# Four stacked graph-attention layers on one core: the first three with smaller TensorE steps, and with sums taken as by-products of additions and ScalarE passes

## The chip, the core and the metric

One of the eight cores of a Trainium2 chip runs the whole program. TensorE (PE) multiplies 128x128 stationary tiles with moving columns into PSUM, VectorE (DVE) and ScalarE (ACT) work element by element and read PSUM, GpSimd (POOL) works on SBUF only, and SyncE (SP) issues DMAs. Each engine takes its instructions strictly in program order and waits on semaphores. The metric is the device time in microseconds (us) of one execution.

## The reference

`x` is 128 graphs of 64 nodes with 256 features, `adj` their 0/1 adjacency matrices. Each of four graph layers is added to its input and normalised:

```python
def _layernorm(x, axis=-1, eps=1e-05):
    m = jnp.mean(x, axis=axis, keepdims=True)
    v = jnp.var(x, axis=axis, keepdims=True)
    return (x - m) / jnp.sqrt(v + eps)
...
# layer 0: 8 heads of 32, masked softmax, relu, output weight
attn = softmax(where(adj, q @ k.T / sqrt(32), -inf)); out = relu(attn @ v) @ Wo
# layer 1: additive scores, softmax over axis 1 (the query index), leaky
Wh = h @ W
e = where(adj > 0, leaky((Wh @ a1)[:, :, None] + (Wh @ a2)[:, None, :]), -9e15)
out = leaky(einsum('bij,bjf->bif', softmax(e, axis=1), Wh))
# layer 2: bilinear scores, elu
h = x @ W.T + b
scores = where(adj == 0, -inf, einsum('bmj,bnj->bmn', h @ attn, h))
out = elu(softmax(scores) @ h)
# layer 3: three rounds of additive attention, layernorm, gelu feed-forward, layernorm
x1 = layernorm(x + agg, g1, beta1); x = layernorm(x1 + gelu(x1 @ W1 + b1) @ W2 + b2, g2, beta2)
...
x = _layernorm(x + _L0(x, adj)); x = _layernorm(x + _L1(x, adj))
x = _layernorm(x + _L2(x, adj)); x = _layernorm(x + _L3(x, adj))
```

Everything is float32.

## The kernel before

The 8192 rows (graph times node) are cut into 16 batches of 512 rows: eight graphs, held as four tiles of 128 rows by 256 features (`xf(i)`). There are six passes over the 16 batches: layer 0 (`l0_*` functions, one for each engine), layer 1 (`l1_*`), layer 2 (`l2_*`), then the three rounds of layer 3 (`ly_*`, l = 0, 1, 2), the last of them followed by a final normalisation (`tail_*`). The text calls the first three the **first stage**, and the rounds round 0, 1 and 2.

The order of the instructions is written by a program: every step of every function has a due time (`START`, `PERIOD`, `DUE`), and for each engine the steps of all passes and batches are merged by due time. In the first stage layer 0 of batch i+2, layer 1 of batch i+1 and layer 2 of batch i are interleaved, so that one batch period holds one piece of each. The three rounds follow and share engines' queues with the end of the stage before.

Float32 products are made from two rounded halves: ScalarE copies a PSUM bank to a rounded tile (`act_hi`), VectorE subtracts it to get the rest (`dve_lo`), and `split3` (L279 to L281) multiplies three times. So a product that is turned for the next product goes PE, ScalarE, VectorE, PE. All eight PSUM banks are assigned by hand: 0 to 4 to layer 0, 5 to transposes, masks and scores of layers 1 and 2, 6 and 7 to their products.

Steps that the change and the prediction speak of:

- Layer 0, PE: `k` and `q` products (L279 to L281, 128x512), scores (L617), transposes of the weights (L624), product with the values in two halves (L637), output product.
- Layer 1, PE: input transposes (L504), `wh` (128x258), mask as four products with a block-diagonal mask `mbd` (L808, made by GpSimd), column scores (L810), product of a block-diagonal weight tile `pbd` with `wh` (L819). VectorE: maximum, subtraction, sum, reciprocal, two scalings into `pbd` (L872 to L886). ScalarE: one Exp over all four tiles.
- Layer 2, PE: transposes (L958), `h` for all features (12 products of 512 columns), `ha` from it with the product of two weights (12 more, from `prep_tensor`, L468), mask (L974), scores (L982), eight transposes that bring `h` back to rows (L991), product (L941), which is made of 64x64 tiles.
- Normalisation, `dve_stats` (L518, L523): after the sum `u` of a layer is stored, VectorE reads each of its four tiles once more for the row statistics, joins them, adds eps; GpSimd takes the power -0.5 (L529); VectorE makes the shift (L533); ScalarE applies both (L539).

## Time and profile before

| | |
|---|---|
| three runs, median (lowest to highest) | 1991.38 us (1986.87 to 1991.83) |
| the profiled execution, its own time | 1990.21 us |
| its span, first to last instruction | 1988.4 us |
| PE busy, weight loads (overlapped) | 1847.8 us (93%), 1600.9 us (81%) |
| VectorE busy | 1609.4 us (81%) |
| ScalarE busy | 1246.7 us (63%) |
| GpSimd busy | 667.7 us (34%) |

The busy shares are means over stages that differ. A PE that is shown as busy is not PE at its peak, since the shown durations of matmuls overlap: in the rows, what one instruction costs is the distance from its start to the start of the next.

### The profile page before, as it was taken

The numbers are of one execution on the slowest core, as the hardware profiler recorded it, in microseconds if no ns is written. First come the engines' busy times: TensorE is split into PE (matmuls) and PEld (weight loads), VectorE is DVE, ScalarE is ACT, GpSimd is POOL, SyncE is SP. The second block draws the span as 40 slices with busy tenths as digits, with TensorE's granted clock in tenths as the row PEclk, the third lists the DMA queues.
The fourth block names the chain that finished last, engine by engine and source line by source line (L and its number), as shares of the span: only waits on it lengthen the run. The fifth ranks groups of instructions, "written<-read, shape, count | busy, mean of one in ns | idle before, by whom it ended". The sixth has DMA issues, their size and how long they took to land.

```text
span 1988.4 us, 42382 instructions
## 1 busy us (share of the span) xinstructions
PE 1847.8 (93%) x16304; PEld 1600.9 (81%) x16304; DVE 1609.4 (81%) x4504; ACT 1246.7 (63%) x2143; POOL 667.7 (34%) x505
## 2 busy tenths in 40 slices
PE   6889999999999749999999999999999999999996
PEld 5677778777777528888888888888888888888885
DVE  1477788778777567988888889888888899999986
ACT  1356766666666536666666666666666667667764
POOL 1013323332332133333333333333333344444431
PEclk7899999999999869999999999999999999999998
DMA  4111112111211024222222222222222222233221
GB/s 138 49 52 47 47 46 65 42 47 36 60 36 33 30 72 125 80 70 70 70 70 70 80 88 80 70 70 69 65 66 70 80 71 80 82 89 91 78 64 64
DMA packets 147961, 134.74 MB, mean 68 GB/s; under 512 B 40240, under 2 KB 143664, under 8 KB 147632
## 3 DMA queue, kind: packets, MB, share of 16 engines
q1 hardware_dynamic: 147760, 132.04, 22.9%
q8 instruction: 129, 2.11, 0.5%
q14 instruction: 72, 0.59, 0.1%
HBM read 90.07 MB, written 33.55 MB: 62 GB/s over the span
## 4 chain that ended last, share of the span: by engine, by line
PE 73%; ACT 11%; DVE 8%; issue 5%; POOL 2%; DMA 1%; SPq 0%; ACTq 0%; POOLq 0%; DVEq 0%
PE bank L279 20%; PE bank L281 19%; PE bank L280 19%; PE bank L941 3%; PE bank L504 3%; PE bank L637 2%; PE bank L819 2%; ACT xr L539 1%; ACT ur L539 1%; POOL n_rstd L529 1%; PE bank L624 1%; DVE ws_l L1244 1%; DVE n_stat L518 1%; ACT bank L1161 1%; ACT ws_h L1168 1%
## 5 line engine op out<-in xcount | busy, mean ns | idle before, releaser
L279 PE MATMUL bank<-f_h,ws_h 128*128 128x256 f32 (+1 forms) x1664 | 487.4, 293 | 18.2 <-ACT junk L835 14.8
L1161 ACT ACTIVATE bank<-bank,ffb 128x512 f32<-128x512 f32 x384 | 253.8, 661 | 366.3 <-PE bank L281 365.0
L281 PE MATMUL bank<-f_h,ws_l 128*128 128x256 f32 (+1 forms) x1664 | 479.2, 288 | 0.0
L280 PE MATMUL bank<-f_l,ws_h 128*128 128x256 f32 (+1 forms) x1664 | 479.1, 288 | 0.0
L1244 DVE TENSOR_TENSOR ws_l<-bank,ws_h 128x512 fp32r<-128x512 f32 x384 | 262.3, 686 | 103.4 <-ACT ws_h L1168 102.1
L279 PEld LDWEIGHTS bank<-f_h,ws_h 128*128 128x128 f32 x1664 | 312.4, 188 | 39.8 <-DVE f_l L511 19.3
L280 PEld LDWEIGHTS bank<-f_l,ws_h 128*128 128x128 f32 x1664 | 313.4, 188 | 16.0
L279 PE MATMUL bank<-xt_h,f_h 128*128 128x512 f32 x768 | 314.5, 409 | 6.8 <-DVE ws_l L1244 3.2
L281 PEld LDWEIGHTS bank<-f_h,ws_l 128*128 128x128 f32 x1664 | 312.8, 188 | 5.6
L280 PE MATMUL bank<-xt_l,f_h 128*128 128x512 f32 x768 | 301.2, 392 | 0.0
L281 PE MATMUL bank<-xt_h,f_l 128*128 128x512 f32 x768 | 299.7, 390 | 0.0
L529 POOL TENSOR_TENSOR n_rstd<-n_ve,mhalf 128x4 f32<-128x4 f32 x160 | 175.1, 1097 | 364.6 <-DVE n_ve L525 363.1
L1168 ACT ACTIVATE ws_h<-bank 128x512 fp32r<-128x512 f32 x384 | 229.2, 597 | 30.1 <-ACT bank L1161 0.7
L1298 POOL TENSOR_TENSOR big<-ur,row 128x1024 f32<-128x1024 f32 x48 | 114.8, 2391 | 354.3 <-DVE big L1254 197.2
L279 PEld LDWEIGHTS bank<-xt_h,f_h 128*128 128x128 f32 x768 | 144.2, 188 | 48.2 <-DVE ws_l L1244 15.2
L281 PEld LDWEIGHTS bank<-xt_h,f_l 128*128 128x128 f32 x768 | 144.4, 188 | 33.0
L280 PEld LDWEIGHTS bank<-xt_l,f_h 128*128 128x128 f32 x768 | 144.5, 188 | 17.3
L539 ACT ACTIVATE ur<-ur,n_nb,n_rstd 128x256 f32<-128x256 f32 x276 | 146.9, 591 | 16.6 <-DVE n_nb L533 16.6
L1301 POOL TENSOR_TENSOR big<-big,row 128x1024 f32<-128x1024 f32 x48 | 115.7, 2410 | 3.7
L511 DVE TENSOR_TENSOR xt_l<-bank,xt_h 128x512 fp32r<-128x512 f32 x128 | 83.4, 682 | 29.8 <-ACT xt_h L508 29.8
L745 POOL TENSOR_SCALAR negm<-adjf 128x256 fp32r<-128x256 f32 x16 | 17.3, 1083 | 248.7 <-PE bank L982 248.4
L518 DVE BATCH_NORM_STATS2 n_stat<-ur 128x6 f32<-128x256 f32 x276 | 99.1, 412 | 0.0
(183 smaller groups left out, 3881.7 us busy)
## 6 DMA issues: line engine op xcount, KB each, us to landing
xr<-xs SPq DMA_DIRECT2D x48, 512.0 KB, 3.9
big<-xs SPq DMA_DIRECT2D x192, 128.0 KB, 3.5
stage<-w SPq DMA_DIRECT2D x18, 512.0 KB, 5.0
adji<-adj_in SPq DMA_DIRECT2D x64, 128.0 KB, 3.9
...
```

The source lines that it names most:

```text
L279: pe.matmul(out_ap, lh, rh, start=first and start, stop=False, skip_group_check=True)
L280: pe.matmul(out_ap, lh, rl, start=False, stop=False, skip_group_check=True)
L281: return pe.matmul(out_ap, ll, rh, start=False, stop=last, skip_group_check=True)
L511: return dve.tensor_tensor(lo[:, k, :], bank[:, b, :], f32(hi[:, k, :]), ALU.subtract)
L518: dve.bn_stats(nm.stat[:, t, :], src[:, t, :]).then_inc(nm.st.sem, 1)
L529: pool.tensor_tensor(nm.rstd[i % 2][:, :], nm.ve[:, :], mhalf[:, :], ALU.pow).then_inc(nm.root.sem, 1)
L539: act.activation(dst[:, t, :], src[:, t, :], ACT.Identity, bias=nm.nb[i % 2][:, t:t + 1], scale=nm.rstd[i % 2][:, t:t + 1]).then_inc(nm.z. ...
L1161: act.activation(bank[:, 4 + f % 2, :], bank[:, 4 + f % 2, :], ACT.Gelu, bias=ffb[:, l * FC + f:l * FC + f + 1]).then_inc(ly["gelu"].sem, 1)
L1168: act.activation(gh[:, m % GSLOTS, :], bank[:, 4 + f % 2, :], ACT.Copy).then_inc(ly["g_hi"].sem, 1)
L1244: dve.tensor_tensor(gl[:, m % GSLOTS, :], bank[:, 4 + f % 2, :], f32(gh[:, m % GSLOTS, :]), ALU.subtract).then_inc(ly["g_lo"].sem, 1)
L1298: pool.tensor_tensor(hb, ur[i % 2][:, :, :], rows4(RL * l + R_G1), ALU.mult).then_inc(ly["hb"].sem, 1)
L1301: pool.tensor_tensor(hb, hb, rows4(RL * l + R_B1), ALU.add).then_inc(ly["hb"].sem, 1)
```

## The change: which passes move, and how the products are cut

- **Layer 1.** The mask is added by two products with the plain mask `negm`, which layers 0 and 2 use too, and no longer by four with `mbd`; GpSimd no longer makes `mbd`. The product with `wh` is eight 64x64-tile products on the compact weights and no longer four 128x128 ones on `pbd`. Inputs are transposed by halves, as layer 2 does.
- **Layer 2.** `ha` is made straight from x with a product of three weights, prepared once at the start by a second set of products; terms that are the same for a whole row of scores fall out in the softmax. The scores use x^T, which ScalarE copies unrounded. `h` is made once, by rows (24 products of 256 columns), and VectorE adds the bias as it copies it out; the eight transposes go.
- **Softmax of layers 1 and 2.** The maximum is negated as it is taken, and ScalarE makes Exp of each of the four tiles with it as the bias, with the row sum as a second output. VectorE's subtraction and sum go.
- **Normalisation of layers 0, 1, 2 and of the tail.** The addition that makes `u` runs tile by tile with the row sum as a second output; VectorE makes the mean; ScalarE squares the difference from the mean of each tile with the row sum as a second output (`act_squares`); VectorE makes the variance. The statistics passes go there; the normalisations inside the rounds keep them. In layer 1 GpSimd's addition comes ahead of VectorE's, not behind it.
- **Layer 0.** The product with the values waits once for all four copies and no longer twice for two each.
- **The order.** All tables are new, and START has a time for each batch.

```diff
-START = (0.00, 0.00, 0.00, 686.46, 1091.16, 1484.32)
-PERIOD = (37.42, 37.42, 37.42, 25.30, 25.62, 26.35)
+START = (
...
-            for i2 in range(KC):
+            for j in range(KC):
                 for o in range(KC):
-                    ins = pe.matmul(bank[:, 0, i2 * D:(i2 + 1) * D], m[:, 0, o, i2 * P:(i2 + 1) * P], m[:, 1, o, :],
-                                    start=(o == 0), stop=(o == KC - 1))
-            ins.then_inc(mixed, 1)
+                    pe.matmul(bank[:, 0, j * D:(j + 1) * D], m[:, 1, o, j * P:(j + 1) * P], m[:, 0, o, :],
+                              start=(o == 0), stop=(o == KC - 1))
             for j in range(KC):
                 for o in range(KC):
                     ins = pe.matmul(bank[:, 1, j:j + 1], m[:, 1, o, j * P:(j + 1) * P], col[:, C_LB + o:C_LB + o + 1],
                                     start=(o == 0), stop=(o == KC - 1))
+            ins.then_inc(mixed, 1)
+            yield
+            pe.wait_ge(turned, 2)
+            for i2 in range(KC):
+                for j in range(KC):
+                    ins = pe.matmul(bank[:, 3, i2 * D:(i2 + 1) * D], mix_t[:, j * D + i2 * P:j * D + (i2 + 1) * P], m[:, 0, j, :],
+                                    start=(j == 0), stop=(j == KC - 1))
+            ins.then_inc(mixed, 1)
+            for o in range(KC):
+                for j in range(KC):
+                    ins = pe.matmul(bank[:, 2, 511 - KC + o:512 - KC + o], m[:, 0, j, o * P:(o + 1) * P], mcol[:, j:j + 1],
+                                    start=(j == 0), stop=(j == KC - 1))
             ins.then_inc(w_pe, 1)
...
+        def dve_mean(dve, nm, i, done):
+
+            dve.wait_ge(*done)
+            if i:
+                dve.wait_ge(*nm.shift.at(i - 1, 1))
+            dve.tensor_scalar(nm.mv[:, :, 0], nm.stat[:, :, 0], -1.0 / D, None, ALU.mult).then_inc(nm.mean.sem, 1)
+
+        def act_squares(act, nm, i, src, out):
+
+            act.wait_ge(*nm.mean.at(i, 1))
+            for t in range(TT):
+                act.activation(out[:, t, :], src[:, t, :], ACT.Square, bias=nm.mv[:, t, 0:1], accum_out=nm.mv[:, t, 1:2]).then_inc(nm.av.sem, 1)
+                if t % 2 and t < TT - 1:
+                    yield
+
+        def dve_variance(dve, nm, i):
+            dve.wait_ge(*nm.av.at(i, TT))
+            dve.tensor_scalar(nm.ve[:, :], nm.mv[:, :, 1], 1.0 / D, EPS, ALU.mult, ALU.add).then_inc(nm.ready.sem, 1)
...
-                dve.tensor_tensor(u[:, 2 * h:2 * h + 2, :], u[:, 2 * h:2 * h + 2, :],
-                                  bank[:, 2 + h, :].rearrange("p (t d) -> p t d", t=2), ALU.add).then_inc(l0["u"].sem, 1)
-            yield
-            yield from dve_stats(dve, n0, i, u, lambda t: l0["u"].at(i, t // 2 + 1))
-            yield
-            dve_shift(dve, n0, i)
+                if i and h == 0:
+                    dve.wait_ge(*n0.mean.at(i - 1, 1))
+                for t in (2 * h, 2 * h + 1):
+                    ins = dve.scalar_tensor_tensor(out=u[:, t, :], in0=bank[:, 2 + h, (t % 2) * D:(t % 2 + 1) * D], scalar=1.0, in1=u[:, t, :],
+                                                   op0=ALU.mult, op1=ALU.add, accum_out=n0.stat[:, t, 0:1])
+                ins.then_inc(l0["u"].sem, 1)
+            dve_mean(dve, n0, i, l0["u"].at(i, 2))
+            yield
+            dve_variance(dve, n0, i)
+            yield
+            dve_shift(dve, n0, i, 1.0)
...
-            for t in range(TT):
-                pe.matmul(bank[:, 5, t * N:(t + 1) * N], mbd[i % 2][:, t, :], eye_r[:, :], start=(t == 0), stop=False, skip_group_check=True)
             pe.wait_ge(*l1["eyes"].at(i, 1))
             pe.matmul(bank[:, 5, 0:TT * N], blocks[:, :], eyes[:, :, :].rearrange("p t j -> p (t j)"),
-                      start=False, stop=True, skip_group_check=True).then_inc(l1["e_ps"].sem, 1)
-            yield
-            pe.wait_ge(*l1["p_norm"].at(i, 2))
+                      start=True, stop=False, skip_group_check=True)
+            for q in range(2):
+                ins = pe.matmul(bank[:, 5, q * P:(q + 1) * P], negm[i % 3][:, 2 * q:2 * q + 2, :].rearrange("p t j -> p (t j)"), ident_r[:, :],
+                                start=False, stop=(q == 1), skip_group_check=True)
+            ins.then_inc(l1["e_ps"].sem, 1)
+            yield
+            pe.wait_ge(*l1["p_norm"].at(i, 1))
             pe.wait_ge(*l1["wh_sb"].at(i, 2))
             pe.wait_ge(*l1["s_sb"].at(i, 2))
             if i:
-                pe.wait_ge(*l2["ha_sb"].at(i - 1, 2))
-            for t in range(TT):
-                ins = pe.matmul(bank[:, 6 + t // 2, (t % 2) * D:(t % 2 + 1) * D], pbd[:, t, :], wh[:, t, :], start=True, stop=True)
-                if t % 2:
-                    ins.then_inc(l1["agg_ps"].sem, 1)
+                pe.wait_ge(*l2["hr_sb"].at(i - 1, 2))
+            for q in range(2):
+                for b in range(2):
+                    for t2 in range(2):
+                        c = 2 * q + b
+                        s = slice(t2 * N, (t2 + 1) * N)
+                        ins = pe.matmul(bank[b * N:(b + 1) * N, 6 + t2, q * D:(q + 1) * D], en[0][s, c, :], wh[s, c, :], start=True, stop=True)
+            ins.then_inc(l1["agg_ps"].sem, 1)
...
-            act.wait_ge(*l1["e_sub"].at(i, 1))
-            act.activation(en[0][:, :, :], en[0][:, :, :], ACT.Exp).then_inc(l1["e_exp"].sem, 1)
+            act.wait_ge(*l1["e_max"].at(i, 1))
+            for c in range(TT):
+                ins = act.activation(en[0][:, c, :], en[0][:, c, :], ACT.Exp, bias=emx1[:, c:c + 1], accum_out=esm1[:, c:c + 1])
+            ins.then_inc(l1["e_exp"].sem, 1)
...
-            dve.tensor_reduce(emx1[:, :], e[:, :, :], AX_X, ALU.max).then_inc(l1["e_max"].sem, 1)
-            dve.wait_ge(*l1["e_max"].at(i, 1))
-            dve.tensor_tensor(e[:, :, :], e[:, :, :], spread(emx1[:, :]), ALU.subtract).then_inc(l1["e_sub"].sem, 1)
+            dve.tensor_reduce(emx1[:, :], e[:, :, :], AX_X, ALU.max, negate=True).then_inc(l1["e_max"].sem, 1)
             yield
             dve.wait_ge(*l1["e_exp"].at(i, 1))
-            dve.tensor_reduce(esm1[:, :], e[:, :, :], AX_X, ALU.add).then_inc(l1["e_sum"].sem, 1)
-            yield
-            dve.wait_ge(*l1["e_sum"].at(i, 1))
             dve.reciprocal(esm1[:, :], esm1[:, :]).then_inc(l1["e_inv"].sem, 1)
             dve.wait_ge(*l1["e_inv"].at(i, 1))
-            if i:
-                dve.wait_ge(*l1["agg_ps"].at(i - 1, 2))
-            for b in range(2):
-                s = slice(b * N, (b + 1) * N)
-                dve.tensor_tensor(pbd[s, :, s], e[s, :, :], esm1[s, :].unsqueeze(2).to_broadcast([N, TT, N]), ALU.mult).then_inc(l1["p_norm"].sem, 1)
+            dve.tensor_tensor(e[:, :, :], e[:, :, :], spread(esm1[:, :]), ALU.mult).then_inc(l1["p_norm"].sem, 1)
...
-            for w, done in ((W2T, "h_ps"), (W2M, "ha_ps")):
-                yield
-                if w == W2M:
-                    pe.wait_ge(*l2["h_sb"].at(i, 2))
-                else:
-                    pe.wait_ge(*l2["xt_lo"].at(i, 2))
-                    pe.wait_ge(*(l1["wh_sb"].at(i + 1, 2) if i < G - 1 else l2["ex"].at(i - 1, 4)))
-                for o in range(KC):
+                pe_xt_by_half(pe, xf(i), 5, k).then_inc(l2["xt_ps"].sem, 1)
+            yield
+            pe.wait_ge(*l2["xt_lo"].at(i, 2))
+            pe.wait_ge(*(l1["wh_sb"].at(i + 1, 2) if i < G - 1 else l2["ex"].at(i - 1, 4)))
+            for o in range(KC):
+                for k in range(KC):
+                    ins = split3(pe, bank[:, 6 + o, :], ws_h[:, W2M, k, o * P:(o + 1) * P], ws_l[:, W2M, k, o * P:(o + 1) * P],
+                                 xth2[:, k, :], xtl2[:, k, :], k == 0, k == KC - 1)
+                ins.then_inc(l2["ha_ps"].sem, 1)
+            for q in range(2):
+                yield
+                pe.wait_ge(*l2["ha_sb"].at(i, q + 1))
+                for b in range(2):
+                    c = slice((2 * q + b) * P, (2 * q + b + 1) * P)
                     for k in range(KC):
-                        ins = split3(pe, bank[:, 6 + o, :], ws_h[:, w, k, o * P:(o + 1) * P], ws_l[:, w, k, o * P:(o + 1) * P],
-                                     xth2[:, k, :], xtl2[:, k, :], k == 0, k == KC - 1)
-                    ins.then_inc(l2[done].sem, 1)
+                        ins = split3(pe, bank[:, 6 + q, b * D:(b + 1) * D], xth2[:, k, c], xtl2[:, k, c],
+                                     ws_h[:, W2T, k, :], ws_l[:, W2T, k, :], k == 0, k == KC - 1, start=(b == 0))
+                ins.then_inc(l2["hr_ps"].sem, 1)
...
-                        ins = pe.matmul(bank[b * N:(b + 1) * N, 5, t * N:(t + 1) * N], ha_t[:, k, s], h_t[:, k, s],
+                        ins = pe.matmul(bank[b * N:(b + 1) * N, 5, t * N:(t + 1) * N], ha_t[:, k, s], x_t[:, k, s],
...
-            if i < G - 1:
-                pe.wait_ge(*l1["t"].at(i + 1, 2))
-            for q in range(2):
-                for b in range(2):
-                    for o in range(KC):
-                        ins = pe.transpose(bank[:, 6 + q, b * D + o * P:b * D + (o + 1) * P], h_t[:, o, (2 * q + b) * P:(2 * q + b + 1) * P], ident[:, :])
-            ins.then_inc(l2["hr_ps"].sem, 1)
-            yield
...
+                act.activation(x_t[:, k, :], bank[:, 5, :], ACT.Copy)
                 act_hi(act, xth2, 5, k).then_inc(l2["xt_hi"].sem, 1)
-            for o in range(KC):
-                yield
-                act.wait_ge(*l2["h_ps"].at(i, o + 1))
-                if i:
-                    act.wait_ge(*a2["e_ps"].at(i - 1, 1))
-                    act.wait_ge(*l2["hr_ps"].at(i - 1, 1))
-                else:
-                    act.wait_ge(c_in, 16)
-                act.activation(h_t[:, o, :], bank[:, 6 + o, :], ACT.Identity, bias=col[:, C_LB + o:C_LB + o + 1]).then_inc(l2["h_sb"].sem, 1)
...
-            act_exp(act, a2, i, en[1])
...
+            for t in range(TT):
+                ins = act.activation(en[1][:, t, :], bank[:, 5, t * N:(t + 1) * N], ACT.Exp, bias=emx2[:, t:t + 1], accum_out=esm2[:, t:t + 1])
+            ins.then_inc(a2["e_exp"].sem, 1)
```

GpSimd's part, the tail and the other layers follow the same pattern.

**PE, first stage, around `wh` of layer 1.** `xr`/`ur` are the inputs of the batches (L504 transposes for layers 0 and 1, L958 for layer 2), `wx_h` the weight of layer 1, `f_h` and `xt_h` the turned inputs; each row of L279 stands for the three products of `split3`, and "..." for repeats of it. Before:

```order
L607 MATMUL bank<-negm,ident_r 128x512 x4
L504 MATMUL bank<-ident,xr 128x128 x4
L617 MATMUL bank<-big 64x64 x64
L958 MATMUL bank<-ident,xr 128x2x64 x4
L279 MATMUL bank<-wx_h,f_h 128x258
...
L504 MATMUL bank<-ident,ur 128x128 x4
L958 MATMUL bank<-ident,xr 128x2x64 x4
L279 MATMUL bank<-wx_h,f_h 128x258
...
L279 MATMUL bank<-f_h,ws_h 128x512
```

and of the change (L300 is `split3`, L669 and L679 are masks and scores of layer 0, L540 and L547 the transposes, L686 those of the weights of layer 0):

```order
L669 MATMUL bank<-negm,ident_r 128x512 x4
L679 MATMUL bank<-big 64x64 x64
L547 MATMUL bank<-ident,ur 128x2x64 x4
L540 MATMUL bank<-ident,xr 128x128 x4
L547 MATMUL bank<-ident,ur 128x2x64 x4
L300 MATMUL bank<-xt_h,ws_h 128x512
...
L300 MATMUL bank<-wx_h,f_h 128x258
...
L300 MATMUL bank<-xt_h,ws_h 128x512
...
L547 MATMUL bank<-ident,xr 128x2x64 x4
L300 MATMUL bank<-wx_h,f_h 128x258
```

The masks and scores of layer 0 now stand ahead of both transposes of layer 1, which have only one other set of transposes between them, and a `q` product stands on each side of the first half of `wh`.

**ScalarE, first stage, the stretch that begins behind the copies of layer 0's normalised output.** `ur1` is the batch of layer 0, `ur0` that of layer 1; L581 are the squares, L601 the application, L551 rounded copies, L733 the copies of layer 0's values. Of the change:

```order
205 L581 ACTIVATE sq,n0_mv<-ur1,n0_mv 128x256 x4
206 L733 ACTIVATE big<-bank 128x512 x2
207 L581 ACTIVATE junk,n1_mv<-ur0,n1_mv 128x256 x2
208 L551 ACTIVATE xt_h0<-bank 128x512
209 L601 ACTIVATE ur1<-ur1,n0_nb1,n0_rstd1 128x256 x4
210 L581 ACTIVATE junk,n1_mv<-ur0,n1_mv 128x256 x2
211 L551 ACTIVATE f1_h<-bank 128x512
```

and before (L539 the application, L673 the values, L508 the rounded copies):

```order
144 L539 ACTIVATE ur0<-ur0,n0_nb0,n0_rstd0 128x256 x4
145 L673 ACTIVATE big<-bank 128x512 x2
146 L508 ACTIVATE f1_h<-bank 128x512
147 L539 ACTIVATE xr2<-xr2,n1_nb1,n1_rstd1 128x256 x2
148 L508 ACTIVATE xt_h0<-bank 128x512
```

Eight passes of 256 columns have come in between the copies and applications, and the last two of them stand ahead of the rounded copy that layer 1's second transposes need.

**PE, the start of the program.** L468 (now L491) is the first product of the layer 2 weights, L502 the second, L482 (L518) products with raw weights that the rounds need. Before:

```order
L468 MATMUL bank<-stage 128x256 x4
L473 MATMUL bank<-col,stage 128x1 x4
L482 MATMUL bank<-col,stage 128x1 x48
L279 MATMUL bank<-xt_h,ws_h 128x512
L280 MATMUL bank<-xt_l,ws_h 128x512
```

and of the change:

```order
L491 MATMUL bank<-stage 128x256 x4
L495 MATMUL bank<-col,stage 128x1 x4
L300 MATMUL bank<-xt_h,ws_h 128x512
...
L502 MATMUL bank<-stage,row 128x256 x4
L507 MATMUL bank<-mcol,stage 128x1 x4
L518 MATMUL bank<-col,stage 128x1 x48
```

One half of the first `k` product has moved ahead, and a second set of products stands ahead of the 48.

## Rows read from the trace of the kernel before

**Rows 1.** Busy us by stretch: PE, PEld, DVE, ACT, POOL; then PE clock, DMA.

```profile
300.00:400.00 100.00, 93.74 (x1266) 78.81 (x1265) 80.15 (x191) 68.09 (x134) 33.94 (x24) 1.00 0.18 53
1600.00:1800.00 200.00, 198.96 (x1351) 174.82 (x1349) 194.00 (x602) 139.65 (x231) 86.41 (x63) 1.00 0.31 88
```

**Rows 2.** Chain of waits, layer 1's product in two batches: start, us, what.

```profile
340.49 1.96 PE bank L819 x8
...
652.52 1.99 PE bank L819 x8
```

**Rows 3.** PE's waits, 200 to 650 us: in total, times, longest.

```profile
PE bank L279 <- ACT junk L835: 12.1, 13, 1.0
PE bank L279 <- ACT big L667: 8.2, 12, 0.7
```

**Rows 4.** Timeline of PE in one batch period: start, shown duration, instruction.

```profile
301.54 1.97 PE L819 MATMUL bank<-junk,pbd 128*128 128x256 f32 x8
303.15 0.47 PE L974 MATMUL bank<-negm,ident_r 128*128 128x256 f32 x1
...
305.56 1.04 PE L991 MATMUL bank<-ident,row 128*128 128x128 f32 x8
306.53 1.10 PE L637 MATMUL bank<-big 64*32 64x64 f32 x64
...
309.07 1.09 PE L941 MATMUL bank<-row,pts 64*64 64x256 f32 x16
310.10 0.50 PE L279 MATMUL bank<-xt_h,ws_h 128*128 128x512 f32 x1
310.44 0.39 PE L280 MATMUL bank<-xt_l,ws_h 128*128 128x512 f32 x1
...
311.59 0.28 PE L279 MATMUL bank<-ws_h,xt_h 128*128 128x256 f32 x1
...
314.42 0.40 PE L279 MATMUL bank<-xt_h,ws_h 128*128 128x512 f32 x1
...
315.59 0.39 PE L281 MATMUL bank<-xt_h,ws_l 128*128 128x512 f32 x1
```

**Rows 5.** Timeline of ScalarE: passes of 256 columns, a rounded copy.

```profile
310.23 0.47 ACT L1034 ACTIVATE row<-bank,esm 128x256 f32<-128x256 f32 x1
...
312.74 0.52 ACT L1035 ACTIVATE u2b<-bank,esm 128x256 f32<-128x256 f32 x1
...
323.74 0.58 ACT L508 ACTIVATE xt_h<-bank 128x512 fp32r<-128x512 f32 x1
```

**Rows 6.** Timeline of VectorE: statistics, a subtraction, multiply with sum.

```profile
311.04 1.40 DVE L518 BATCH_NORM_STATS2 n_stat<-ur 128x6 f32<-128x256 f32 x4
...
324.35 0.69 DVE L511 TENSOR_TENSOR xt_l<-bank,xt_h 128x512 fp32r<-128x512 f32 x1 [0.77 <-ACT xt_h L508]
...
711.25 0.42 DVE L1188 CUSTOM_DVE_ANT_0 junk<-xr,row 128x256 f32<-128x256 f32 x1
711.60 0.08 DVE L1188 DVE_READ_ACCUMULATOR2_ANT ssi<- 128x1 f32 x1
```

**Rows 7.** Chain of waits, start of the program: start, us, what.

```profile
22.40 3.33 PE bank L468 x8
```

**Rows 8.** Chain of waits at the end of the first stage.

```profile
713.51 0.79 PE bank L279
...
719.56 0.50 PE bank L279
```

**Rows 9.** Timeline of GpSimd: one multiplication in each batch of the rounds.

```profile
807.13 2.42 POOL L1298 TENSOR_TENSOR big<-ur,row 128x1024 f32<-128x1024 f32 x1 [14.34 <-DVE u2b L1254]
...
1435.31 2.38 POOL L1298 TENSOR_TENSOR big<-ur,row 128x1024 f32<-128x1024 f32 x1 [0.15 <-DVE big L1254]
...
1619.34 2.39 POOL L1298 TENSOR_TENSOR big<-ur,row 128x1024 f32<-128x1024 f32 x1 [3.47 <-DVE u2b L1254]
...
1875.40 2.39 POOL L1298 TENSOR_TENSOR big<-ur,row 128x1024 f32<-128x1024 f32 x1 [3.47 <-DVE u2b L1254]
```

277 lines of the change are left out of this document (161 added, 116 removed), and 48 rows, old and new, of tables (DUE, START).

## The prediction

> **What bounds the kernel now.** I read the busy shares by stretch first, then, for the stretches that differ, PE's waits, the chain of waits, and the timelines of single engines.
>
> In the first stage (batches of layers 0 to 2 interleaved) PE is busy for 93.7 of 100 us, VectorE for 80.2, ScalarE for 68.1 [rows 1]. One product of layer 1 returns every (652.52 - 340.49) / 8 = 39.0 us [rows 2]: that is the batch period, and 15 of them make up most of the stage. Between 200 and 650 us, 11.5 periods, PE's two largest waits are for the copy of `wh` (12.1 us) and for a copy of a `k` half (8.2 us) [rows 3]: 20.3 / 11.5 = 1.8 us a period. Both are round trips PE to ScalarE to PE with too little other PE work between. So PE's own work sets the period, and these waits come on top; VectorE and ScalarE have room.
>
> In the rounds of layer 3 the multiplication on GpSimd marks the batches: (1435.31 - 807.13) / 25 = 25.13 us a batch in rounds 0 and 1, (1875.40 - 1619.34) / 10 = 25.61 in the middle of round 2, and (1619.34 - 1435.31) / 7 = 26.29 at the passage from round 1 to round 2 [rows 9]. In round 2 VectorE is busy for 194 of 200 us beside a PE at 199 [rows 1]: the tail's work lies there, and VectorE is nearly the bound.
>
> **The change, part by part: PE in the first stage.** Costs are distances from start to start.
>
> - Layer 1's product: 303.15 - 301.54 = 1.61 us now; the 64x64 form that replaces it is that of layer 2's product, 310.10 - 309.07 = 1.03 [rows 4]. That is -0.58.
> - The eight transposes of `h`: 306.53 - 305.56 = 0.97 go [rows 4].
> - `h` by rows: 24 products took 314.42 - 311.59 = 2.83 us, and 512-column products follow each other at (315.59 - 314.42) / 5 = 0.234, so twelve take 2.81 [rows 4]: +0.02.
> - The masks: two products for four, with the same columns in all. At 0.12 each, as a transpose, they save 0.24; by columns nothing. I take -0.1.
> - The change of tile shape: the product behind layer 2's starts its successor after 310.44 - 310.10 = 0.34 where 0.234 is usual [rows 4], so about 0.1 for one more such product.
>
> The Trainium skill says against this step, under TensorEngine Tiling (Array Packing), Key Properties, that a change of tiling mode drains TensorE. The row agrees that there is a cost and sizes it: 0.1 us. With no drain the sum would be 0.1 x 16 = 1.6 us better.
>
> Together 0.58 + 0.97 - 0.02 + 0.1 - 0.1 = 1.5 us less PE work a period.
>
> **The waits.** In the new order a `q` product and a transpose stand between the halves of `wh`, and other products between the `k` halves, so I let both old waits go: -1.8. Two new ones appear. Layer 1's second transposes now have four other transposes (0.49 us) ahead of them, not 1.6 us of masks and more; they need a ScalarE copy (0.58 us, [rows 5]) and a VectorE subtraction (0.69, [rows 6]) of the first ones: at least 1.27 - 0.49 = 0.8 us, and 1.5 if the two squares ahead of that copy are late. I take 1.1. Behind it the second `q` product and layer 2's transposes wait for ScalarE, whose queue is dense there: 0 to 1.5, I take 0.8. Period: 39.0 - 1.5 - 1.8 + 1.9 = 37.6 us; fifteen periods give -21.
>
> **ScalarE and VectorE in the first stage.** ScalarE is busy 0.681 x 39.0 = 26.6 us a period. Twelve squares come in. A pass of 256 columns with one pointer operand repeats every (312.74 - 310.23) / 7 = 0.36 us [rows 5]. No row shows a ScalarE sum output; the nearest, VectorE's, is a second instruction of 0.08 us that is hidden from the outside (711.25 to 711.60: 0.35 for both) [rows 6]. Lower bound 0.36, upper 0.47 + 0.2 if nothing overlaps; I take 0.44, so 5.3 us. Eight Exp of 64 columns for two of 256: at 0.44 each as an upper value, less about 0.8, +2.7. The copies of x^T stand for those of `h`. Sum 34.6 of 37.6 us: 92%. It fits, without much room. VectorE loses twelve statistics passes at 0.33 each (four in 1.40 us with overlap, [rows 6]), their joins and four softmax passes, and gets three means: about 31.3 less 6. It is off the path in either case. GpSimd loses the `mbd` masks; nothing waits for that.
>
> **The start.** The second set of weight products is of the same form as the first, 3.33 us at that clock [rows 7], and with a copy on ScalarE ahead of it and the same weight preparation behind it, it is in series with the 48 products that close PE's queue. The half `k` product that moved ahead gives its own time back. +4.5, between 2 and 8.
>
> **The end of the first stage.** PE starves there: the last batch runs its chain alone. `h` and its copy leave it, 719.56 - 713.51 = 6.05 us [rows 8], but `ha` then runs with PE just as cold (+2.5), and `h` by rows stands ahead of the scores (+2.8). Each normalisation puts four squares, a mean and one more hand-off (2.4 us) where statistics took 1.8: +0.6, three times; layer 1's addition in the new order costs 1.2. VectorE reaches round 0's first sum earlier, since the statistics of the last batch no longer stand ahead of it: about -3. The product of layer 1 gives -0.6. Sum -1.5, between -6 and +4: both ends by leaving out either side.
>
> **The rounds.** Rounds 0 and 1 keep their operations. The excess at the passage to round 2 is 7 x (26.29 - 25.13) = 8.1 us; the new order brings round 2's first steps in earlier, and I give back 5 of it (0 to 8). In round 2 the tail takes a statistics pass off VectorE (1.4 us and joins, against one mean), so its batches should fall to the 25.13 of the others: at most 0.48 x 14 = 6.7, I take 6. ScalarE, 139.7 of 200 us there [rows 1], has room for four squares. At the very end the longer normalisation costs 1.
>
> Sum: -21 + 4.5 - 1.5 - 5 - 6 + 1 = -28 us from the profiled execution's own 1990.2 (span 1988.4 and 1.8 around it): 1962. The median of the runs is 1.2 us above that execution, less than the terms are certain by.
>
> **The rivals.**
>
> - *ScalarE becomes the bound.* With squares at 0.67 and Exp at 0.5 it would have 26.6 + 8.0 + 3.2 = 37.8 us of work a period, and with waits in its own queue 39. Then the first stage gains nothing: 4.5 - 1.5 - 5 - 6 + 1 = -7, 1983. For it speaks that it waits in order for three engines; against it, that sums hide their cost on VectorE.
> - The Trainium skill, ScalarE: Activation LUTs, Rules for kernel authors, tells authors to give additions, products and maxima to VectorE, not to ScalarE. Followed here, it would expect this first rival. The trace so far shows equal costs: 0.33 us for a statistics pass, 0.36 for a ScalarE pass.
> - *All new waits are covered.* Then the period is 39.0 - 1.5 - 1.8 + 0.5 = 36.2, fifteen give -42, the whole -49: 1941. For it: the longer order distances; against: the 0.8 us round trip has nothing to cover it.
> - *The work is saved but waits grow back, and the rounds keep their periods.* PE has 6% of idle time in the first stage whatever stands in the order; a period of 38.5 with the start's cost and no gain in the rounds leaves about -4: 1986.
> - *Slower.* The ScalarE instruction with a sum output drains the engine. Twenty such a period, at x us each, make 26.6 - 0.8 + 20x. The other terms give back 7, so the whole passes 1990 plus 6 when the period rises by 13 / 15 = 0.9 to 39.9: x = 0.70 us. At 0.75 the period is 40.8, 15 x 1.8 - 7 = +20: 2010. The nearest rows (0.36 to 0.47 for the pass, 0.08 for the read) are well under that.
>
> **How the numbers follow.** About 0.3%, 6 us, is what a measurement of this kernel can tell from no change. Forecast 0.50 (own range 1952 to 1974), ScalarE bound 0.17, all covered 0.13, waits grow back 0.12, slower 0.08. Faster: 0.50 + 0.17 + 0.13 = 0.80; same 0.12; slower 0.08. The range leaves out the slower case, half of the fourth and half of the third: 1944 to 1988.
>
> **What would show it.** Layer 1's product every 37.6 us; PE's waits for `wh` and `k` gone, a new one of about 1 us a period for layer 1's second transposes; ScalarE busy near 90% in the first stage, VectorE near 67%; a ScalarE square repeating every 0.44 us or so; the first mask of layer 0 about 4 us later; GpSimd's multiplication every 25.1 us in round 2 too. A ScalarE that is busy for 97% or more, squares of 0.6 us, or a first stage with PE's waits over 4 us a period would prove me wrong.

## The result, and the profile after

Median of five runs: 1978.03 us (1976.97 to 1981.78) after the change, 1988.77 us (1986.87 to 1991.83) before. The ratio is 0.9946, 95% interval 0.9932 to 0.9961: faster by 0.54%, 10.7 us where 28 were forecast. The profiled execution of the changed kernel (1981.78, span 1980.0) is the longest of its five; other kernels below have the same first stage and show its usual length.

Busy time by stretch, with the columns and stretches of [rows 1]:

```profile
300.00:400.00 100.00, 90.91 (x1432) 74.90 (x1431) 64.04 (x166) 86.07 (x240) 24.48 (x19) 1.00 0.22 59
1600.00:1800.00 200.00, 197.37 (x1328) 171.95 (x1326) 185.51 (x587) 149.37 (x291) 79.78 (x64) 1.00 0.31 89
```

In the first stage VectorE (third) went from 80 to 64 and ScalarE (fourth) from 68 to 86, as forecast. In round 2 VectorE went from 194.0 to 185.5, and yet TensorE went down, from 198.96 to 197.37: there it waits more with a less busy VectorE. This line holds the error of the forecast.

Timeline of TensorE, layer 1's product eight batches apart (for [rows 2]), and TensorE's waits from 200 to 650 us (for [rows 3]):

```profile
344.92 0.66 PE L887 MATMUL bank<-junk,en 64*64 64x256 f32 x7
...
643.55 1.09 PE L887 MATMUL bank<-junk,en 64*64 64x256 f32 x16 [1.15 <-DVE row L1121]
```

```profile
PE bank L547 <- DVE f_l L554: 13.6, 12, 1.5
PE bank L300 <- ACT u2b L1098: 11.0, 10, 2.2
PE bank L547 <- ACT xr L601: 5.9, 13, 0.7
PE bank L547 <- ACT ur L601: 3.4, 8, 0.6
```

The period is (643.55 - 344.92) / 8 = 37.3 us, forecast 37.6. Both old waits have left the top of the list; the new ones are those forecast: layer 1's second transposes (L547 for `f_l`), about 1.1 us a period, and layer 2's exponentials (`u2b`), 0.9. A third wait, for ScalarE's applied rows (L601), takes 0.8 a period; it took 0.4 before (L539 there).

Timeline of ScalarE, squares with a sum and the read of the sum:

```profile
313.12 0.51 ACT L581 ACTIVATE sq<-xr,n_mv 128x256 f32<-128x256 f32 x1 [0.47 <-DVE n_mv L575]
313.53 0.19 ACT L581 ACTIVATION_READ_ACCUMULATOR sq<-xr,n_mv 128x1 f32 x1
313.62 0.49 ACT L581 ACTIVATE sq<-xr,n_mv 128x256 f32<-128x256 f32 x1
```

A square repeats after 0.50 us, where I took 0.44: the read of the sum is not hidden here as it is on VectorE.

Timeline of GpSimd, the multiplication of [rows 9] for the same four batches (2, 27, 34 and 44 of 48):

```profile
792.28 2.40 POOL L1366 TENSOR_TENSOR big<-ur,row 128x1024 f32<-128x1024 f32 x1 [13.30 <-DVE u2b L1322]
...
1421.61 2.41 POOL L1366 TENSOR_TENSOR big<-ur,row 128x1024 f32<-128x1024 f32 x1 [14.19 <-DVE big L1322]
...
1604.51 2.38 POOL L1366 TENSOR_TENSOR big<-ur,row 128x1024 f32<-128x1024 f32 x1
...
1865.16 2.38 POOL L1366 TENSOR_TENSOR big<-ur,row 128x1024 f32<-128x1024 f32 x1
```

Against before the changed kernel is ahead by 14.9, 13.7, 14.8 and 10.2 us. Rounds 0 and 1 take 25.17 us a batch (25.13), the passage 182.9 for seven batches (184.0), and the middle of round 2 takes (1865.16 - 1604.51) / 10 = 26.07 where it took 25.61. Round 2 gives 4.6 us back in ten batches; I had it gaining.

### The profile page after: what moved, and what is told of

It reads as the page before. It is cut to its first block, busy times and chain, and to the rows that moved or that the text cites. A ratio compares the mean times of both kernels' runs of the same rounds, so it can differ in the third digit from the quotient of the medians.

```text
span 1980.0 us, 43417 instructions
## 1 busy us (share of the span) xinstructions
PE 1821.3 (92%) x16480; PEld 1569.7 (79%) x16480; DVE 1505.5 (76%) x4391; ACT 1377.4 (70%) x2880; POOL 605.3 (31%) x473
## 4 chain that ended last, share of the span: by engine, by line
PE 73%; ACT 13%; DVE 8%; issue 4%; DMA 1%; POOL 1%; SPq 0%; ACTq 0%; POOLq 0%; DVEq 0%
PE bank L300 21%; PE bank L302 19%; PE bank L301 19%; PE bank L1009 2%; PE bank L540 2%; ACT xr L601 2%; ACT ur L601 1%; ACT junk L581 1%; ACT sq L581 1%; PE bank L547 1%; PE bank L697 1%; PE bank L686 1%; ACT u2b L1098 1%; ACT f_h L551 1%; PE bank L1167 1%
## 5 line engine op out<-in xcount | busy, mean ns | idle before, releaser
L300 PE MATMUL bank<-f_h,ws_h 128*128 128x256 f32 (+1 forms) x1600 | 460.7, 288 | 6.3 <-DVE f_l L554 5.4
L302 PE MATMUL bank<-f_h,ws_l 128*128 128x256 f32 (+1 forms) x1600 | 454.2, 284 | 0.0
L301 PE MATMUL bank<-f_l,ws_h 128*128 128x256 f32 (+1 forms) x1600 | 453.9, 284 | 0.0
L1312 DVE TENSOR_TENSOR ws_l<-bank,ws_h 128x512 fp32r<-128x512 f32 x384 | 263.0, 685 | 117.1 <-ACT ws_h L1237 116.8
L591 POOL TENSOR_TENSOR n_rstd<-n_ve,mhalf 128x4 f32<-128x4 f32 x160 | 163.6, 1023 | 533.9 <-DVE n_ve L587 444.6
L300 PE MATMUL bank<-xt_h,f_h 128*128 128x512 f32 x768 | 317.0, 413 | 7.8 <-DVE xt_l L554 4.2
L300 PEld LDWEIGHTS bank<-f_h,ws_h 128*128 128x128 f32 x1600 | 300.6, 188 | 28.1 <-DVE f_l L554 12.8
L301 PEld LDWEIGHTS bank<-f_l,ws_h 128*128 128x128 f32 x1600 | 301.6, 189 | 13.5
L302 PEld LDWEIGHTS bank<-f_h,ws_l 128*128 128x128 f32 x1600 | 301.0, 188 | 2.9
L300 PEld LDWEIGHTS bank<-xt_h,f_h 128*128 128x128 f32 x768 | 144.3, 188 | 48.5 <-issue 10.8
L601 ACT ACTIVATE ur<-ur,n_nb,n_rstd 128x256 f32<-128x256 f32 x276 | 146.3, 600 | 2.2 <-DVE n_nb L595 2.1
L540 PE MATMUL bank<-ident,ur 128*128 128x128 f32 x440 | 67.8, 279 | 29.0 <-ACT ur L601 14.0
L1257 DVE CUSTOM_DVE_ANT_0 junk<-xr,row,col 128x256 f32<-128x256 f32 x192 | 87.5, 493 | 0.0
```

The source lines that it names most:

```text
L300: pe.matmul(out_ap, lh, rh, start=first and start, stop=False, skip_group_check=True)
L301: pe.matmul(out_ap, lh, rl, start=False, stop=False, skip_group_check=True)
L302: return pe.matmul(out_ap, ll, rh, start=False, stop=last, skip_group_check=True)
L540: ins = pe.transpose(bank[:, b, t * P:(t + 1) * P], src[:, t, k * P:(k + 1) * P], ident[:, :])
L591: pool.tensor_tensor(nm.rstd[i % 2][:, :], nm.ve[:, :], mhalf[:, :], ALU.pow).then_inc(nm.root.sem, 1)
L601: act.activation(dst[:, t, :], src[:, t, :], ACT.Identity, bias=nm.nb[i % 2][:, t:t + 1], scale=nm.rstd[i % 2][:, t:t + 1]).then_inc(nm.z. ...
```

## The experiments

Times are medians; ratios are against the kernel before on the same chip, whose median was 1988.77 to 1990.46 in the five series. "Period" is GpSimd's multiplication from batch 34 to 44, divided by ten; "passage" is batch 27 to 34.

| kernel | order of round 2 | tail | period | passage | us | ratio (95%) |
|---|---|---|---|---|---|---|
| before | old | old | 25.61 | 184.0 | 1988.77 | 1 |
| changed | new | new | 26.07 | 182.9 | 1978.03 | 0.9946 (0.9932 to 0.9961) |
| e2 | new | old | 26.84 | 185.3 | 1988.42 | 0.9993 (0.9983 to 1.0002) |
| e6 | old | new | 25.29 | 194.0 | 1982.77 | 0.9963 (0.9948 to 0.9978) |
| e11 | old, sooner | new | 25.24 | 195.0 | 1984.40 | 0.9970 (0.9958 to 0.9981) |
| e12 | old, later | new | 25.25 | 203.6 | 1992.37 | 1.0012 (1.0003 to 1.0021) |
| e5 | rounds 0 and 1's | new | 29.46 | 179.3 | 2014.45 | 1.0124 (1.0109 to 1.0140) |
| e1 | new, rows first | new | 25.99 | 184.2 | 1979.76 | 0.9946 (0.9932 to 0.9961) |
| e7 | e1, 4 us sooner | new | 25.97 | 185.6 | 1979.51 | 0.9949 (0.9937 to 0.9962) |
| e9 | e1, Exp later | new | 25.99 | 183.2 | 1979.31 | 0.9943 (0.9930 to 0.9955) |
| e10 | e9, applied rows later | new | 26.32 | 183.6 | 1983.28 | 0.9968 (0.9955 to 0.9980) |
| e13 | new, leaky later | new | 25.76 | 182.3 | 1977.99 | 0.9934 (0.9922 to 0.9947) |
| e14 | e1 and e13 | new | 25.45 | 184.1 | 1974.18 | 0.9913 (0.9898 to 0.9928) |
| e15 | e1, GpSimd sooner | new | 25.46 | 182.4 | 1973.53 | 0.9918 (0.9905 to 0.9932) |

**e1: the value rows first on SyncE.** The changed kernel's timelines of SyncE's queue and of TensorE in one batch of round 2:

```profile
1753.75 0.36 SPq L1403 DMA_DIRECT2D big<-xs  x1
1754.21 2.53 SPq L1392 DMA_DIRECT2D big<-xs  x4
```

```profile
1761.59 1.09 PE L1009 MATMUL bank<-big,pts 64*64 64x256 f32 x16 [1.19 <-issue]
```

L1403 loads the tail's `x3` and waits for the addition of the batch before; the value rows (L1392) stand behind it, though what they themselves wait for is long done. They take some 4 us to land, and the products that need them start at 1761.59, late by 1.19.

```diff
-        (-44.49, -44.39, 17.87, 67.96),
+        (-44.49, -44.39, 17.87, 69.20),
```

> One due time of SyncE in round 2 is changed, 67.96 to 69.20, so that the load of the tail's x3 rows stands behind, not ahead of, the load of the value rows two batches later. Theory A (SyncE's queue): in round 2 the value rows are issued only after the tail's addition of the batch before, because the x3 load ahead of them waits for it; they land about when the 64x64 aggregation products ask (issue 1754.2 to 1756.7, products at 1761.6 after a wait of 1.2 us). With the rows first these waits go, the batch period in round 2 falls from 26.07 to about 25.65, and 14 of them give -5 us against the changed kernel: about 1973. Theory B (ScalarE's four squares in the tail make the round slower): nothing changes, 1977 to 1979, period 26.0 to 26.1.

1979.76 us, period 25.99. The rows are now issued 10 us earlier (1743.75, x3 at 1753.28) and the wait is gone, but the period stays: something else is behind it. Theory A explains a wait, not the period.

**e2: the old tail in the new order.**

```diff
-            for t in range(TT):
-                ins = dve.scalar_tensor_tensor(out=u2[:, t, :], in0=u2[:, t, :], scalar=1.0, in1=x3[:, t, :],
-                                               op0=ALU.mult, op1=ALU.add, accum_out=n2.stat[:, t, 0:1])
...
+            dve.tensor_tensor(u2, u2, x3, ALU.add).then_inc(ly["u3"].sem, 1)
+            yield
+            yield from dve_stats(dve, n2, G + i, u2, lambda t: ly["u3"].at(i, 1))
...
-            yield from act_squares(act, n2, G + i, u2, sq)
```

> The tail of round 2 alone goes back: plain addition, row statistics on VectorE, no squares on ScalarE; all due times stay as in the changed kernel. Theory A (SyncE's queue): the value rows are as late as before, so the period in round 2 stays at 25.9 to 26.2 and the whole at 1976 to 1981. Theory B (the squares): the period goes back to 25.6 and the whole to about 1972.

1988.42 us, period 26.84: slower than either theory allowed. The squares are no cause of the loss, they are worth 0.78 us a batch here, 10.4 us in all, and the new order costs 26.84 - 25.61 = 1.23 a batch. What round 2 loses comes from its order; e6 tests that from the other side.

**e3: layer 0's value products in halves.** In the first batches TensorE stops three times, for 1.7, 2.0 and 1.3 us (at 149, 192 and 231 us), in the middle of groups that wait for nothing that the profile shows. The first of these stops in the changed kernel:

```profile
149.04 0.21 PE L697 MATMUL bank<-big 64*32 64x64 f32 x1 [1.69 <-issue]
```

```diff
-        (0.00, 4.45, 6.87, 11.00, 16.11, 27.89, 33.40, 34.80, 38.00, 38.69, 50.91, 51.92, 56.85, 57.28, 62.61, 66.61, 68.02),
+        (0.00, 4.45, 6.87, 11.00, 16.11, 27.89, 33.40, 34.80, 38.00, 38.69, 50.91, 51.92, 56.85, 57.28, 59.85, 62.61, 66.61, 68.02),
...
-                    for r in range(RG):
+                        for r in (2 * half, 2 * half + 1):
```

> Layer 0's probability by value products are issued in two halves again, the first half a group of 12 row products earlier; no instruction is added. Theory C (fetch of instructions): in batches 1 to 4 TensorE stops for 1.7, 2.0 and 1.3 us in the middle of groups that wait for nothing, behind the 64 small products in one piece, each time while a 16 KB instruction packet is under way; with the burst cut in half these stops go, -4 to -5 us: about 1974. Rival: the stops come from a transfer that meets the packet, not from the burst; they stay, or move to other batches, 1977 to 1980.

1979.58 us (0.9947, 0.9932 to 0.9962): no gain. The three stops go, and a new one of 1.2 us comes earlier, among the value products at 80 us; layer 1's fourth product comes 114.4 us after the first (115.9 to 120.8 in the kernels without this edit), but the period rises from 37.3 to 37.9. That packets of instructions cause the stops is not shown. The rise has a cause that the timeline shows. The value products in one piece, in the changed kernel:

```profile
380.44 1.48 PE L697 MATMUL bank<-big 64*32 64x64 f32 x128
381.85 0.50 PE L300 MATMUL bank<-xt_h,ws_h 128*128 128x512 f32 x1
```

One piece takes 1.41 us; each half takes 1.03 in e3 and took 1.03 before. So splitting costs 0.65 us a period, and the changed kernel had gained as much by not splitting, which the prediction did not price.

**e4 and e8: the statistics of layers 0 to 2 back on VectorE,** behind the addition (e4, shown), or where the join of the squares stood (e8).

```diff
-            dve_mean(dve, n0, i, l0["u"].at(i, 2))
+            for _ in dve_stats(dve, n0, i, u, lambda t: l0["u"].at(i, 2)):
+                pass
             yield
-            dve_variance(dve, n0, i)
             yield
-            dve_shift(dve, n0, i, 1.0)
+            dve_shift(dve, n0, i)
...
-            yield from act_squares(act, n0, i, xf(i), sq)
+            yield
```

> In layers 0 to 2 the row statistics go back to VectorE (statistics passes right behind the addition, no sums from the additions, no squares on ScalarE); the smaller TensorE steps, the order and the tail of round 2 stay. Theory D: ScalarE, 86 to 90% busy there, is what the new TensorE waits go back to (0.6 us for layer 0's applied rows and 0.9 us for layer 2's exponentials a period), so without the squares (12 x 0.50 us a period) the period falls from 37.2 to about 36.4, -12 us: about 1966. Rival: the statistics passes (about 2.2 us for each normalisation with their joins) stand in VectorE's queue ahead of the subtractions that the transposes wait for, so the period rises to 38 or more: 1990. Equal effects of both: 1975 to 1981.

> As the run with the statistics of layers 0 to 2 back on VectorE, but each block of statistics passes stands where the join of the squares stood, later in VectorE's queue, not right behind the addition. Theory H (what the squares save in the first stage is VectorE's queue, in which the passes delay the subtractions for TensorE, whatever the busy share): some of the +30 us goes, as the passes stand behind those subtractions, but the normalisation itself is later; 1990 to 2005. Rival (the first stage suffers from the place alone): it comes back to 1978 to 1985.

2009.85 us (1.0100, 1.0083 to 1.0117) and 1994.16 (1.0019, 1.0010 to 1.0028); periods of the first stage 39.1 and 38.4. TensorE's waits of e4, 200 to 650 us, and its busy time:

```profile
PE bank L300 <- DVE f_l L554: 15.9, 11, 1.5
PE bank L547 <- DVE f_l L554: 12.2, 12, 1.4
```

```profile
300.00:400.00 100.00, 89.85 (x1291) 75.26 (x1291) 70.78 (x177) 68.08 (x165) 24.58 (x19) 0.98 0.18 52
```

ScalarE falls to 68% and VectorE is only at 71%, but TensorE's products (L300) wait 15.9 us for VectorE's `f_l`, where the changed kernel has 1.5. Theory D falls: in this order a dense ScalarE costs less than the statistics in VectorE's queue, and the squares are worth 16 to 32 us. H's time holds: with the passes later in the queue (e8) half comes back. Its mechanism is not shown: e8 still waits 25.8 + 3.9 us for `f_l`, as much as e4's 12.2 + 15.9, and what went are waits for `u2b` (12.1 to 1.9) and for layer 1's addition on VectorE (L957, 10.0 to under 0.3). Both wait about twice as long for `f_l` as the changed kernel (13.6 + 1.5). A part of e8's period is its clock: granted 0.95 to 0.98 in the stretches of 100 us from 200 to 600 us, where the changed kernel has 0.98 to 1.00.

**e5: one order for all rounds; e6: the order of before with the new tail.** Below, the batches' starts and TensorE's due times in round 2: those of the changed kernel, of e5 and of e6; the other engines' change likewise. For e5 the tail stands 8.5 later; for e6 its steps stand beside the places of the old ones.

```diff
-    (1497.23, 1522.50, 1547.77, 1573.04, ...
-        (0.00, 17.89, 24.21, 42.70, 43.38, 46.65, 48.05, 51.09, ...
...
+    (1490.45, 1515.90, 1541.35, 1566.80, ...
+        (0.00, 21.35, 30.09, 46.84, 47.27, 51.12, 53.93, 56.39, ...
...
+    (1473.81, 1500.16, 1526.51, 1552.86, ...
+        (-0.24, 20.75, 53.38, 71.36, 72.10, 75.27, 79.29, 79.97, ...
```

> Round 2 takes the due times of rounds 0 and 1 (its batches start 25.45 apart, straight behind round 1's); the tail's steps are 8.5 later, its x3 load stands behind the value rows. Theory E (the order of round 2): the changed kernel's own order for round 2 costs both the passage (7 batches in 182.9 where 7 x 25.17 = 176.2 would be usual) and the period (26.06); without it the passage costs 178 and the period 25.5, so 14 x 0.5 + 5 = 12 us less: 1966. Rival F (the tail's steps, wherever they stand, cost VectorE's and ScalarE's queues about 0.9 us a batch): the period stays at 26, only the passage gains: 1973. Against both: the last batch's end gets longer by up to 8 us, since the longer lag of rounds 0 and 1 holds to the end.

2014.45 us: the passage falls to 179.3 as theory E has it, but the period rises to 29.46, and TensorE waits 14.3 us in 200 for `xt_l`. That order has no place for the tail; nothing on E and F follows.

> Round 2 takes the order of the kernel before (its due times and its distance of 26.35), with the new tail: sums from the additions, squares on ScalarE behind the copies of x^T, where it waited for 3.8 us before. Theory E: old order with old tail had a period of 25.61, new order with old tail 26.84, new order with new tail 26.06; so the new tail is worth -0.78 and the new order costs +1.23. If the two add up the period would be 24.8, which TensorE's work (25.1 a batch) does not allow: 25.15 to 25.3, that is 14 x 0.8 = 11 us less than the changed kernel, 1966 to 1968. Rival F (the new tail needs the new order): 26 or more, 1978 or slower.

Period 25.29: theory E in the period. Round 2 of e6, with the columns of [rows 1], 1640 to 1840 us:

```profile
1640.00:1840.00 200.00, 200.00 (x1367) 176.43 (x1366) 191.95 (x614) 158.03 (x301) 83.29 (x64) 1.00 0.30 87
```

TensorE has no idle time left. But the passage rises to 194.0 and takes most of it back, 1982.77 in all.

**e11 and e12: e6 with the rounds at another distance; e7: e1 likewise.**

```diff
-    START[5] = (1473.81, 1500.16, ...
+    START[5] = (1470.81, 1497.16, ...
+    START[5] = (1478.81, 1505.16, ...
```

> Round 2 in the order of the kernel before with the new tail, all its steps 3.0 sooner against round 1. In round 2 nothing changes: period 25.3. Only the passage moves, which took 194.0 where the kernel before took 184.0. Theory K (the planned distance leaves a hole): it shrinks by 3, 1980. Rival L (round 2's attention steps stand in VectorE's queue ahead of lower parts that TensorE needs): sooner is worse, 1985 to 1992.

> The same with all steps of round 2 5.0 later than in the run with the old order. Theory K: the hole grows by 5, 1987. Rival L: the steps meet others in the queues, the passage comes back to 184 to 188, and with the period of 25.3 the whole is 1973 to 1977.

> The changed kernel with the value rows ahead of the x3 load, and all steps of round 2 due 4.0 earlier against those of round 1. Theory G (the passage's hole is a matter of the distance between the rounds): the passage falls from 182.9 to 184.2 to about 179, -4 us: 1973. Rival: round 2's first steps then stand in the queues ahead of steps of round 1 that TensorE needs, and the waits only move: 1976 to 1980.

Passages of 195.0, 203.6 and 185.6 us. Later is worse by 9.6, so L falls; sooner is no better, so K and G do not hold either. What bounds the passage stays open.

**e9 and e10: ScalarE's order in round 2,** the Exp (e9), and the applied rows as well (e10).

```diff
-        (12.45, 20.77, 41.37, 41.39, 44.15, 44.71, 48.23, 49.03, ...
+        (12.90, 20.77, 41.37, 41.39, 44.15, 44.71, 48.23, 49.03, ...
+        (12.90, 20.77, 42.35, 42.38, 44.15, 44.71, 48.23, 49.03, ...
```

> The changed kernel with the value rows ahead of the x3 load, and in round 2 ScalarE's layer-3 Exp (due 12.45, now 12.90) one place later: behind the copy of a Gelu's result, not between the Gelu and that copy. Theory J (ScalarE's queue): the Exp and its table load, 1.3 + 0.4 us, hold that copy back, and VectorE's lower part and TensorE's second product wait for it; the period in round 2 falls from 25.99 to 25.7 or less, -4 us or more: 1974 to 1975. Rival: the waits move to the next copy, since the loads of tables take the same time wherever they stand: 25.95 to 26.05, 1978 to 1980.

> As the run with the Exp behind the copy, and the four applied rows of layer 3's first normalisation (due 41.37 and 41.39, now 42.35 and 42.38) also behind the copy of a Gelu's result instead of ahead of it. Theory J: the copy and the lower part come 2 us earlier, the transposes 0.6 us later; the period falls a little more, to 25.4 to 25.6, 1971 to 1973. Rival: the transposes of x wait for the applied rows, so the 0.6 us come back as a wait of TensorE there, and the period is that of the run without this step, or up to 0.4 longer.

25.99 and 26.32: theory J falls, but e10 is a hint. Applied rows behind one copy more (0.60 us) cost 0.33 a batch, and TensorE's transposes wait 0.26 a batch for them: they are on the path that closes the period. What else lies on it, the chain of work in round 2 of e1 shows, 1606 to 1866 us:

```profile
by line: PE bank L300 18.3%; PE bank L301 16.1%; PE bank L302 16.1%; DVE en L1279 8.2%; DVE ur L1296 5.9%; DVE n_stat L561 5.0%; DVE ws_l L1312 4.9%; PE bank L1009 3.9%; PE bank L540 3.4%; issue 3.3%; ACT bank L1230 2.6%; ACT ws_h L1237 2.3
```

Behind TensorE's products the largest share is one VectorE step, L1279, about 2.1 us in each of the ten batches.

**e13, e14 and e15: VectorE beside GpSimd.** L1279 is layer 3's leaky step. Round 2 of the changed kernel, timelines of GpSimd and of VectorE:

```profile
1662.89 2.41 POOL L1369 TENSOR_TENSOR big<-big,row 128x1024 f32<-128x1024 f32 x1
```

```profile
1663.34 0.41 DVE L1277 TENSOR_TENSOR en<-bank,ssi 128x256 f32<-128x256 f32 x1
1663.78 1.80 DVE L1279 SCALAR_TENSOR_TENSOR en<-en 128x256 f32<-128x256 f32 x1
```

The leaky step (L1279), both inputs in SBUF, starts while GpSimd adds and ends 0.28 us after it; the step ahead of it, with one input in PSUM, takes its 0.41 beside the same addition. Groups by line, first rounds 0 and 1, then round 2 (busy, mean ns):

```profile
L1279 DVE SCALAR_TENSOR_TENSOR en<-en 128x256 f32<-128x256 f32 x25 | 10.6, 425 | 0.9
```

```profile
L1279 DVE SCALAR_TENSOR_TENSOR en<-en 128x256 f32<-128x256 f32 x10 | 18.5, 1845 | 0.3
```

In the kernel before the same step takes 424 to 425 ns in all rounds. The Trainium skill (SBUF — State Buffer, Who interferes with whom) says that a VectorE instruction with two SBUF inputs contends with a GpSimd instruction that reads SBUF, and calls the lock on the ports they share exclusive. These rows agree: 1845 ns for 425.

```diff
-        (-9.41, -6.91, -4.03, -3.66, -2.88, 6.11, 9.89, ...
+        (-9.41, -6.91, -4.03, -3.66, -2.88, 9.30, 9.89, ...
```

e13 has this edit of VectorE's order, e14 has it with e1's. e15 has e1's and, instead, GpSimd's addition ahead of the mask's steps:

```diff
-        (-21.03, 35.25, 51.69, 58.78, 80.00),
+        (-21.03, 35.25, 51.69, 54.75, 80.00),
```

> The changed kernel with one due time of VectorE in round 2 changed, 6.11 to 9.30: layer 3's addition of scores and its leaky step, the one with two SBUF inputs, stand behind the statistics of the first normalisation, not ahead of them. Theory M (VectorE waits for GpSimd): in the changed kernel the leaky step lies in GpSimd's 128x1024 addition in every batch of round 2 and takes 1.85 us (up to 2.41) where it takes 0.42 in rounds 0 and 1, in the kernel before and in the runs with the old order; behind it stand the statistics on which TensorE's next transposes hang. Moved out of the addition it takes 0.42 again, and the period falls from 26.06 to 25.3 to 25.7 (the rest by the value rows that are late): 14 x 0.6 = 8 us, 1970. Rival (the leaky step is long but off the path): the period stays at 26.0 or more, 1978.

> The same together with the value rows ahead of the x3 load on SyncE. Theory M: with both waits gone TensorE's own work bounds round 2, a period of 25.2 to 25.4, 14 x 0.75 = 10 us: 1967 to 1969. Rival: 25.9 to 26.0 as with the value rows alone, 1978.

> The other side of the same pair: the leaky step stays, GpSimd's 128x1024 addition goes ahead of the mask's three short steps (due 58.78, now 54.75), with the value rows ahead of the x3 load. Theory M: the leaky step then meets only short GpSimd steps (0.4 to 1.1 us) and takes 0.4 to 1.5 us, the period is between 25.3 and 25.8, 1969 to 1975. Rival: 25.9 to 26.0, 1978.

Periods 25.76, 25.45 and 25.46. The leaky step in round 2 of e14 (in e15 it took 772 ns on the mean from 1640 to 1840 us, at its old place, where it now meets the mask's short steps):

```profile
L1279 DVE SCALAR_TENSOR_TENSOR en<-en 128x256 f32<-128x256 f32 x10 | 4.2, 424 | 0.3
```

The chain of e14 in round 2, 1606 to 1866 us:

```profile
by line: PE bank L300 29.8%; PE bank L301 29.0%; PE bank L302 28.9%; PE bank L1009 4.3%; PE bank L540 4.1%; PE bank L1167 1.8%; PE bank L1164 1.3%; PE bank L1000 0.8%
```

VectorE has left the chain, in e13 and e15 as well. The same pair undone from either side gives the same period, in e15 with the step at its old place in VectorE's queue, so the collision is the cause. (In e15 GpSimd's result also comes sooner; what that is worth by itself was not run.) With the value rows left late the gain is half (e13); the rows alone gave 0.08 (e1): each wait covers the other. Round 2 of e14, 1640 to 1840 us:

```profile
1640.00:1840.00 200.00, 200.00 (x1364) 175.56 (x1363) 182.44 (x610) 155.28 (x300) 76.37 (x63) 1.00 0.30 90
```

TensorE is busy throughout, in e15 as well: both periods are its own work. The whole fell by 3.9 us against the changed kernel, where 14 x 0.62 = 8.7 would be expected. In the two profiled executions, 5.3 apart, the ten batches gave 6.2 and the rest of round 2 only 0.8; the first stage gave 0.5, the passage took 1.2 back and rounds 0 and 1 took 0.9. By their ratios e14 and e15 are faster than both kernels (0.9913 and 0.9918 against 0.9946 and 1).

## Why the prediction was right or wrong

**The first stage was right in sum, not in all its terms.** Forecast: start +4.5, loop -21, end -1.5, -18 in all. GpSimd's multiplication of batch 2 came 14.9 us earlier than before in the changed kernel's profile, and 13.0 to 20.2 earlier in the twelve kernels that have its first stage (all but e3, e4 and e8). By layer 1's first and last product: start +3.9 (+1.2 to +4.4 in the twelve; my lower bound of 2 was too high), loop -15.4 (-13.8 to -19.8), end about -3.

**The loop's first three periods gained nothing.** The gain a period that I forecast came in the middle of the stage (37.3 us for 39.0), but the first three periods took 119.3 us together (115.9 to 120.8 in the twelve) where they took 115.8 before. Two things that I had at nothing lie there: the three stops of e3, and a lower granted clock. From 112 to 232 us it was 1.00 before and 0.96 in the changed kernel; behind the stop at 149 us it was 0.66 of the full 2.4 GHz from 150 to 155. Of the changed kernel and the twelve, the six with 0.99 there took 115.9 to 117.0 us, the one with 0.97 took 117.1, the five with 0.96 took 118.2 to 119.4 and the one with 0.94 took 120.8. Much of what differs between executions of this first stage goes with this clock.

**Inside the period two errors met.** Between 200 and 600 us TensorE's work fell by 2.6 us a period (from 187.8 of 200 us at 39.0, to 182.3 at 37.3), not by 1.5. The terms that I had came out (layer 1's product takes 1.03 us in most batches, as forecast); what I put at nothing makes the rest: layer 0's value products in one piece (-0.65), its weights' transposes in the new order (1.68 us for 1.96), its masks and scores (-0.17). The idle time grew by 0.9, not by 0.1: the two new waits came to 2.0 (forecast 1.9), ScalarE's applied rows to 0.8 for 0.4 before, and short waits make the rest.

**VectorE was not off the path.** I wrote that it is "off the path in either case". e4 and e8 show the opposite for the new order: with the statistics on it the period is 1.1 to 1.8 us longer, at 71 to 75% busy. The busy share did not say so; the waits for its subtractions did.

**ScalarE did not become the bound.** The square cost 0.50 us, the share was 86 to 90%. The rule of the Trainium skill that I weighed for the first rival (ScalarE: Activation LUTs, Rules for kernel authors) sends additions, products and maxima to VectorE for their cost per element, with a figure for bf16 (here all is float32). By cost the rows agree: 0.50 us for a square with its sum, 0.33 for a statistics pass. The time went the other way: the squares on ScalarE were worth 16 to 32 us.

**The step that failed is the term for round 2, -6.** I priced the tail's operations and gave the new order no price in the middle of round 2. The operations did two thirds of what I said in the old order, -0.32 a batch (e6 against before; I had -0.48), where TensorE's own work then bounds the round, and -0.78 in the new (e2 against the changed kernel). The new order cost +1.23 with the old tail and 0.78 with the new. Two waits make 0.62 of these 0.78: VectorE's leaky step inside GpSimd's addition, and the value rows behind the `x3` load on SyncE (26.07 to 25.45 without them). The prediction looks at GpSimd's queue for the first stage alone and at SyncE's nowhere.

**The passage, -5, failed as well:** 182.9 against 184.0 is -1. Only e5 shortened it by more than 2 us, at a far longer period, and the cause is open. The very end cost 0.6 (forecast 1); rounds 0 and 1, priced at nothing, cost 1 to 3.

In the profiled execution, forecast in brackets: first stage -14.9 (-18), rounds 0 and 1 +1.1 (0), passage -1.1 (-5), round 2 with the very end +6.4 (-5). Together that is the -8.4 between the two spans (1980.0 and 1988.4); the medians are 10.7 apart. Round 2 with its end makes 11 of the 20 us that are missing.
